# Edge blocks of a graph network padded to 128 slots, with their attributes split into high and low parts before they are scattered

## The chip, the cores and the metric

The kernel runs on one core of one Trainium2 chip. The metric is the device time of one execution in microseconds. Three runs of the kernel before took 3475.53, 3481.20 and 3485.67 us, a median of 3481.2 us.

## What is computed

A layer over a graph of 6250 nodes (256 features each) and 106250 edges (64 attributes each). A message-passing part and a linear attention both read the normalized x; their sum with x goes through a mixture of 8 experts. The change touches the message-passing part alone. Cut to it, the reference is:

```python
xn = _layernorm(x, axis=-1)
# _L0_gnn_ref(xn, stack([src, dst]), edge_attr_64, ...)
edge_in = jnp.concatenate([h[row], h[col], edge_attr], axis=-1)
msg = jax.nn.relu(edge_in @ W1.T + b1) @ W2.T + b2
agg = jax.ops.segment_sum(msg, row, num_segments=h.shape[0])
gx = agg @ W_ih.T + b_ih
gh = h @ W_hh.T + b_hh
```

The kernel splits W1 into the part for h[row] (table P), for h[col] (table Q, in DRAM as q_tab) and for the attributes (w1c), so that an edge's hidden vector is P[row] + Q[col] + attributes x w1c, and it sums the relu of that by row before it multiplies by W2 (folded into W_ih).

## The kernel before

The program is a row of stages, each of which ends before the next begins: prepare, nodes, edges, gru, routing, experts, combine.

**prepare** (L163). Every edge is given a slot in a list sorted by blocks of 128 source nodes (49 blocks). VectorE counts the edges of each block (L334), rounds each count up to a whole number of pairs, a pair being two tiles of 128 slots (L352 to L354), and computes every edge's slot (L372). The list lies in DRAM as sorted_d, one row of EW = 66 floats for each slot: 64 attributes, the destination, the row within the block. It has NG = 464 pairs whatever the input. SyncE first fills all of it with padding rows (L277), that is destination 0 and row -1, so that a padding slot gathers row 0 of q_tab and adds to nothing. Also on SyncE, x is read into x1_all (L280).

**nodes** (L398). The edges' rows are written to their slots in 83 batches of 10 x 128 edges, with two buffers `ea`. For a batch, SyncE loads the attributes (load_edges, L454) once the buffer's last scatters have landed; VectorE writes destination, row and slot numbers beside them (make_meta, L460), waiting only for those scatters; GpSimd waits for both and issues 10 indirect DMAs (scatter, L468). Between these calls each engine does the stage's other work, in the order in which the code is written:

- a first loop of 25 turns (L517, L599, L692, L768), two tiles of 128 nodes in each: VectorE's order for a tile is make_meta, then the work on P, h x W_hh and the softmax of q from L783 to L810, and after the second tile the next two tiles' normalized x (L774). SyncE's order for a tile is load_edges, the stores of xn, q and v, then of qs (L529) and gh (L531), each behind a wait for VectorE's or ScalarE's result. TensorE transposes the two xn tiles and does five products for each.
- two maxima over k on VectorE (L816), then a loop of MID = 7 turns of two batches each, beside the context product of the attention;
- a loop of LATE = 8 turns of two batches each, beside the attention's output (three double tiles in a turn), and a last batch.

**edges** (L878). The sorted list is worked off pair by pair, 8 pairs (RING) in a turn of a loop. SyncE loads four pairs at a time into one of two buffers `eb` (L928), once the gathers of the buffer's last four have landed. GpSimd issues two indirect gathers a pair, one for each tile, from q_tab into one of four slots `qg` (L949), each slot free when add_q of four pairs earlier is done. TensorE's order in a step is transposes(pair + 2), hidden(pair), summed(pair - 2) (L995 to L1005), and VectorE's is add_q(pair), low_parts(pair + 2), onehot(pair + 4), relu_low(pair - 1), add_s(pair - 2) (L1109 to L1121). Both read the blocks' numbers of a turn into registers at its head (L996, L1104). low_parts makes the low half of the attributes' two-part split, 64 by 256, from the transposed tile in PSUM. Summing a pair takes three products into one bank (L989 to L991): the first tile in two parts of the single-pass fp32r type, the second in full fp32; one VectorE addition then adds the bank to the block's sums (L1101).

## Time and profile before

| what | value |
| --- | --- |
| median of three runs | 3481.2 us |
| the profiled execution's own time | 3484.17 us |
| its span, first to last instruction | 3482.5 us |
| mean granted TensorE clock | 0.836 |
| busy: TensorE / VectorE / ScalarE / GpSimd | 70% / 62% / 36% / 55% |
| GpSimd's indirect scatters (L474) | 830, first at 226.3 us, last at 1298.2 us |
| GpSimd's indirect gathers (L949) | 928, first at 1311.1 us, last at 2513.4 us |

Busy shares are of the whole span, over stages with different limits, so they name no bound by themselves. GpSimd's DMA instructions are counted as busy while it makes their descriptors. The span plus 1.7 us gives the execution's own time. A row of the trace has the start of an instruction, its duration, its engine, its line and its tiles; in square brackets stands how long its engine sat idle before it and what ended that.

### The profile page before, as it was taken

To read this page: it belongs to the slowest core of one execution; us is meant where nothing else is said; L and a number is where in the kernel's file an instruction comes from. 1 tells how busy PE (TensorE), PEld (TensorE's weight loads), DVE (VectorE), ACT (ScalarE), POOL (GpSimd) and SP (SyncE) were. 2 spreads that over 40 slices of the span, in tenths; PEclk is the share of its full clock that TensorE was granted. 3 is DMA by queue.
4 is the path that set the end of the run, shared out by engine and by line. 5 is a ranking of instruction groups with operands and counts; after the bars stand their busy time and mean duration, and the time that the engine had idled before them with its cause. 6 is when DMAs were issued, how large, how long until landed. Compare 5 with 4: busy or idle time off the path is not lost. (4 is left out here: it accounts for less than half of the span.)

```text
span 3482.5 us, 57630 instructions
## 1 busy us (share of the span) xinstructions
PE 2434.9 (70%) x13175; PEld 1779.1 (51%) x13176; DVE 2172.1 (62%) x5049; ACT 1269.5 (36%) x3239; POOL 1924.0 (55%) x1968
## 2 busy tenths in 40 slices
PE   2017767667335447999999999999799970888880
PEld 1003333333224326777777777777544470777770
DVE  8984444444203337888888888888556653555654
ACT  1002111111224323454544545445356520655540
POOL 0037777777776777777777777777500006222215
PEclk7558878878556658999999999999899955999995
DMA  9614444444334534444444444444844422222215
GB/s 354 219 31 148 132 137 133 136 134 131 92 83 127 144 116 108 131 128 132 128 131 131 129 132 128 132 132 128 88 125 131 120 92 92 79 67 88 80 34 153
DMA packets 404084, 429.77 MB, mean 123 GB/s; under 512 B 155786, under 2 KB 324534, under 8 KB 403016
## 3 DMA queue, kind: packets, MB, share of 16 engines
q1 hardware_dynamic: 324887, 259.44, 24.2%
q0 software_dynamic: 79152, 169.80, 18.3%
q8 instruction: 20, 0.33, 0.0%
q14 instruction: 25, 0.20, 0.0%
HBM read 288.79 MB, written 147.67 MB: 125 GB/s over the span
## 5 line engine op out<-in xcount | busy, mean ns | idle before, releaser
L949 POOL DMA_INDIRECT qg<-q_tab,eb x928 | 902.5, 972 | 311.5 <-issue 214.2
L474 POOL DMA_INDIRECT sorted_d<-ea,slot_i x830 | 803.9, 969 | 271.7 <-issue 236.3
L1032 ACT ACTIVATE r_high<-hq 128x256 fp32r<-128x256 f32 x464 | 194.0, 418 | 607.0 <-DVE hq L1086 607.0
L1086 DVE TENSOR_TENSOR hq<-bank,qg 128x512 f32<-128x512 f32 x464 | 319.6, 689 | 151.7 <-DMA qg<-q_tab,eb 88.2
L978 PE MATMUL bank<-big_p,ohT 128*128 x1856 | 366.3, 279 | 0.0
L975 PE MATMUL bank<-w1c_high,eaT 128*128 128x256 f32 x928 | 340.0, 366 | 0.0
L964 PE MATMUL bank<-ident_r,onehots 128*128 128x128 f32 x928 | 263.3, 351 | 65.0 <-DVE onehots L1072 42.5
L464 DVE COPY ea<-dst_i 128x10 int32 (+1 forms) x83 | 14.8, 178 | 440.5 <-DMA sorted_d<-ea,slot_i 429.6
L991 PE MATMUL bank<-r_full,onehots 128*128 128x257 f32 x928 | 279.0, 382 | 0.0
L605 PE MATMUL bank<-ident,xn 128*128 128x128 f32 x100 | 27.3, 427 | 340.8 <-DVE xn L774 340.8
L976 PE MATMUL bank<-w1c_low,eaT 128*128 128x256 f32 x928 | 260.3, 281 | 0.0
L615 PE MATMUL bank<-fused_w,xnT 128*128 128x512 f32 x400 | 234.1, 739 | 34.9 <-ACT xnT L697 34.9
L980 PE MATMUL bank<-p,ohT 128*128 x928 | 254.1, 274 | 0.0
L989 PE MATMUL bank<-r_high,onehots 128*128 128x258 f32 x464 | 177.8, 383 | 91.0 <-DVE r_low L1092 89.7
L1072 DVE TENSOR_TENSOR onehots<-iota_f,eb 128x256 fp32r<-128x256 f32 x464 | 197.4, 426 | 27.3 <-DMA eb<-sorted_d 13.2
L965 PE MATMUL bank<-ident,eb 128*64 128x128 f32 x928 | 206.7, 274 | 0.0
L1078 DVE TENSOR_TENSOR eaT<-bank,eaT 64x256 fp32r<-64x256 f32 x464 | 193.8, 418 | 15.2 <-ACT eaT L1026 0.9
L1092 DVE SCALAR_TENSOR_TENSOR r_low<-hq,r_high 128x256 fp32r<-128x256 f32 x464 | 194.6, 419 | 0.2
L605 PEld LDWEIGHTS bank<-ident,xn 128*128 128x128 f32 x100 | 16.7, 201 | 347.8 <-issue 346.9
L1101 DVE TENSOR_TENSOR big_s<-big_s,bank 128x257 f32 x464 | 192.7, 415 | 1.8 <-PE bank L991 1.8
L1798 POOL DMA_DIRECT2D y_d<-y x64 | 35.0, 550 | 278.4 <-DVE y L1769 278.1
L1033 ACT ACTIVATE r_full<-hq 128x256 f32<-128x256 f32 x464 | 186.1, 401 | 0.0
(291 smaller groups left out, 6021.7 us busy)
## 6 DMA issues: line engine op xcount, KB each, us to landing
sorted_d<-big_s SPq DMA_DIRECT2D x116, 264.0 KB
eb<-sorted_d SPq DMA_DIRECT2D x116, 264.0 KB
ea<-in_edge_attr SPq DMA_DIRECT2D x83, 320.0 KB, 3.8
gh_d<-gh SPq DMA_DIRECT2D x50, 384.0 KB
ght<-gh_d SPq DMA_DIRECT2D x50, 384.0 KB, 3.1
incoming<-in_L_ffn_w SPq DMA_DIRECT2D x16, 1024.0 KB, 5.2
qg<-q_tab,eb POOLq DMA_INDIRECT x928
sorted_d<-ea,slot_i POOLq DMA_INDIRECT x830
```

The lines of the kernel that those rows point to most:

```text
L474: g.indirect_dma_start(out=s.sorted_d, out_offset=OFF(ap=slot_i[:, h, j:j + 1], axis=0), in_=ea[:, h, j, :], in_offset=None).then_inc(scat ...
L615: last = nc.tensor.matmul(s.bank[bank][:, 0:right.shape[2]], xnT[:, j, c, :], right[:, c, :], start=c == 0, stop=c == 1)
L949: g.indirect_dma_start(out=qg[:, q, j, :], out_offset=None, in_=s.q_tab, in_offset=OFF(ap=eb[:, c, n % LOAD, j, ED:ED + 1].bitcast(I32), a ...
L964: nc.tensor.transpose(bank[:, (2 + j) * P:(3 + j) * P].bitcast(F32R), onehots[:, n, j, :], ident_r[:, :])
L965: last = nc.tensor.transpose(bank[0:ED, j * P:(j + 1) * P], eb[:, c, n % LOAD, j, 0:ED], s.ident[:, :])
L975: nc.tensor.matmul(into, both, w1c_high[:, :], start=True, stop=False)
L976: nc.tensor.matmul(into, both, w1c_low[:, :], start=False, stop=False)
L978: nc.tensor.matmul(into, ohT[:, q, j, :], s.big_p[:, ds(block_of * 2 * H + part * H, H)], start=False, stop=False)
L980: last = nc.tensor.matmul(into, ohT[:, q, j, :], s.p3[:, ds(block_of * H, H)], start=False, stop=True)
L991: last = nc.tensor.matmul(into[:, 0:SW], onehots[:, n, 1, :].bitcast(F32), r_full[:, n % 4, :], start=False, stop=True)
L1072: v.tensor_tensor(onehots[:, n, :, :], s.iota_f[:, :].unsqueeze(1).to_broadcast([P, 2, P]), rows, ALU.is_equal).then_inc(oh_ok, 1)
L1086: v.tensor_tensor(hq[:, n % 4, :, :].rearrange("p j f -> p (j f)"), s.bank[2 + b][:, :], qg[:, q, :, :].rearrange("p j f -> p (j f)"), ALU ...
```

## The change

A tile, not a pair, becomes the unit of padding. Counts are rounded up to 128 and the list has NGT = 880 tiles, that is NG = 440 pairs; each tile has its own block number. The sum of each tile goes to a bank of its own by one full fp32 product (two a pair, of 257 columns), and VectorE adds each to its own block's sums, so add_s runs twice a pair; the banks for this come from the transposes, which keep two instead of four. The fp32r split of the relu (relu_low, r_high, r_low) goes.

The attributes are split into high and low parts when the rows are built: make_rows waits for the load of the attributes as well, rounds 128 x 640 values into the row's second 64 columns, writes destination, row and slot as before, waits for its own rounding and subtracts in place. A row has 130 floats now (520 bytes, 264 before), so scatters and loads move twice the bytes. low_parts goes; the transpose of a tile's attributes is of 128 x 128 (64 x 128 before) and is evacuated in one piece. GpSimd no longer waits for the load itself.

Instead of the whole list, only each block's last tile and the tiles behind the last block are filled, by two indirect DMAs of GpSimd in prepare, with 64 rows of padding from each partition; the numbers of these tiles come from the counts. Registers with block numbers are read twice in a turn of 8 pairs, by TensorE and VectorE. In nodes, some tiles now share memory with gh, with waits for gh's stores before they are used.

```diff
-PAIR = 2 * P
...
-NG = -(-((E + NB * (PAIR - 1)) // PAIR) // RING) * RING
-SLOTS = NG * PAIR
-PR = 8
-EW = ED + 2
+NGT = -(-((E + NB * (P - 1)) // P) // (2 * RING)) * 2 * RING
+NG = NGT // 2
+SLOTS = NGT * P
+PADROWS = P // 2
+EW = 2 * ED + 2
+AT_DST, AT_ROW = 2 * ED, 2 * ED + 1
...
+        padding = s.big_p[:, :].bitcast(F32)[:, 0:PADROWS * EW].rearrange("p (r w) -> p r w", w=EW)
...
-                ch.then(g.memset(prefill, 0.0))
-                ch.then(g.memset(prefill[:, :, EW - 1:EW], -1.0))
...
+                ch.then(g.memset(pad_tile[:, :], float(SLOTS)))
+                g.sem_inc(masks, 1)
+                ch.then(g.memset(padding, 0.0))
+                ch.then(g.memset(padding[:, :, AT_ROW:EW], -1.0))
+                g.wait_ge(pad_ok, 1)
+                apart(s, g)
+                for h in range(2):
+                    g.indirect_dma_start(out=s.sorted_d.rearrange("(k r) w -> k (r w)", r=PADROWS),
+                                         out_offset=OFF(ap=pad_i[:, h:h + 1], axis=0),
+                                         in_=padding.rearrange("p r w -> p (r w)"), in_offset=None,
+                                         bounds_check=SLOTS // PADROWS - 1, oob_is_err=False).then_inc(padded, 16)
+                g.wait_ge(padded, 32)
...
-                sorted_v = s.sorted_d.rearrange("(k p r) w -> k p r w", p=P, r=PR)
-                fills = SLOTS // (P * PR)
-                with sp.Fori(0, fills) as k:
-                    sp.dma_start(sorted_v[ds(k, 1)].rearrange("k p r w -> p (k r) w"), prefill).then_inc(pad_out, 16)
-                s.pads = 2 + NTX - REAL + fills
+                s.pads = 2 + NTX - REAL
                 sp.wait_ge(pad_out, 16 * s.pads)
+                sp.wait_ge(padded, 32)
...
+                v.tensor_copy(pad_tile[:, 0:NB], incl[:, :])
+                v.tensor_scalar(pad_tile[:, 64:64 + NB], s.iota_f[:, 1:NB + 1], incl[:, NB - 1:NB], None, ALU.add)
...
+                ch.mark(v.tensor_copy(inclT[:, :], s.bank[4][0:NB, 0:1]))
+                for h in range(2):
+                    ch.mark(v.tensor_scalar(pad_at[:, h:h + 1], s.bank[4][:, 0:1], 2.0, float(h - 2), ALU.mult, ALU.add))
+                ch.all_but(0)
+                ch.then(v.tensor_scalar(pad_at[:, :], pad_at[:, :], 0.0, None, ALU.max))
+                v.tensor_copy(pad_i[:, :], pad_at[:, :]).then_inc(pad_ok, 1)
...
+        def make_rows(v, h, turn):
+
+            v.wait_ge(ea_in[h], 16 * turn + 16)
             v.wait_ge(scattered[h], 16 * STEP * (turn + 1))
             cols = ds((2 * turn + h) * STEP, STEP)
-            v.tensor_copy(ea[:, h, :, ED:ED + 1].bitcast(I32).rearrange("p a b -> p (a b)"), s.dst_i[:, cols])
-            v.tensor_copy(ea[:, h, :, ED + 1:EW].rearrange("p a b -> p (a b)"), s.rowl[:, cols])
-            v.tensor_copy(slot_i[:, h, :], s.pos[:, cols]).then_inc(meta, 1)
+            v.tensor_copy(ea[:, h, :, ED:2 * ED].bitcast(F32R), ea[:, h, :, 0:ED]).then_inc(high_made, 1)
+            v.tensor_copy(ea[:, h, :, AT_DST:AT_ROW].bitcast(I32).rearrange("p a b -> p (a b)"), s.dst_i[:, cols])
+            v.tensor_copy(ea[:, h, :, AT_ROW:EW].rearrange("p a b -> p (a b)"), s.rowl[:, cols])
+            v.tensor_copy(slot_i[:, h, :], s.pos[:, cols])
+            v.wait_ge(high_made, 2 * turn + h + 1)
+            v.tensor_tensor(ea[:, h, :, 0:ED].bitcast(F32R), ea[:, h, :, 0:ED], ea[:, h, :, ED:2 * ED], ALU.subtract).then_inc(meta, 1)
...
-            g.wait_ge(ea_in[h], 16 * turn + 16)
...
+                        make_rows(v, j, i + 1)
...
+        r_full = sb("r_full", [P, 4, 2, SW])
...
-        TR_BANKS = (0, 1, 4, 5)
-        src_v = s.sorted_d.rearrange("(k g p j) w -> k p g (j w)", g=LOAD, p=P, j=2)
+        TR_BANKS, S_BANKS = (0, 1), ((4, 5), (6, 7))
+        src_v = s.sorted_d.rearrange("(k g p) w -> k p g w", g=2 * LOAD, p=P)
...
-                    sp.dma_start(eb[:, c, :, :, :].rearrange("p g j w -> p g (j w)"),
+                    sp.dma_start(eb[:, c, :, :, :].rearrange("p g j w -> p (g j) w"),
...
-                        last = nc.tensor.transpose(bank[0:ED, j * P:(j + 1) * P], eb[:, c, n % LOAD, j, 0:ED], s.ident[:, :])
+                        last = nc.tensor.transpose(bank[:, j * P:(j + 1) * P], eb[:, c, n % LOAD, j, 0:2 * ED], s.ident[:, :])
...
-                    pe.wait_ge(rl_ok, pair + 1)
-                    pe.wait_ge(s_ok, pair + 1)
-                    into = s.bank[6 + b]
-                    nc.tensor.matmul(into[:, 0:SW + 1], onehots[:, n, 0, :], r_high[:, n % 4, :], start=True, stop=False)
-                    nc.tensor.matmul(into[:, 0:H], onehots[:, n, 0, :], r_low[:, n % 4, :], start=False, stop=False)
-                    last = nc.tensor.matmul(into[:, 0:SW], onehots[:, n, 1, :].bitcast(F32), r_full[:, n % 4, :],
-                                            start=False, stop=True)
+                    pe.wait_ge(r_ok, pair + 3)
+                    pe.wait_ge(s_ok, 2 * pair + 2)
+                    for j in range(2):
+                        last = nc.tensor.matmul(s.bank[S_BANKS[n % 2][j]][:, 0:SW], onehots[:, n, j, :].bitcast(F32),
+                                                r_full[:, n % 4, j, :], start=True, stop=True)
...
+                def load_blocks(pair):
+                    _, blk = nc.values_load_multi_w_load_instructions(
+                        s.blk_i[0:1, ds(2 * pair, 2 * LOAD)], engines=(mybir.EngineType.PE,), min_val=0, max_val=NB - 1,
+                        skip_runtime_bounds_check_because="the table is capped at the last block")
+                    return blk
...
+                        if n % LOAD == 0:
+                            blk = load_blocks(pair)
...
-                    nc.scalar.copy(eaT[0:ED, q, :], bank[0:ED, 0:2 * P]).then_inc(t_ok, 1)
+                    nc.scalar.copy(eaT[:, q, :, :], bank[:, 0:2 * P].rearrange("p (j n) -> p j n", j=2)).then_inc(t_ok, 1)
...
-                    nc.scalar.activation(r_high[:, n % 4, 0:H], hq[:, n % 4, 0, :], ACT.Relu)
-                    nc.scalar.activation(r_full[:, n % 4, 0:H], hq[:, n % 4, 1, :], ACT.Relu).then_inc(r_ok, 1)
-
-                act.wait_ge(r_one, 2)
+                    nc.scalar.activation(r_full[:, n % 4, :, 0:H], hq[:, n % 4, :, :], ACT.Relu).then_inc(r_ok, 1)
...
-                def low_parts(pair, n):
-                    q = n % 4
-                    v.wait_ge(t_ok, pair + 3)
-                    v.tensor_tensor(eaT[ED:P, q, :], s.bank[TR_BANKS[q]][0:ED, 0:2 * P], eaT[0:ED, q, :].bitcast(F32),
-                                    ALU.subtract).then_inc(low_ok, 1)
...
-                def relu_low(pair, n):
-                    b = n % 2
-                    v.wait_ge(r_ok, pair + 3)
-                    v.scalar_tensor_tensor(out=r_low[:, n % 4, :], in0=hq[:, n % 4, 0, :], scalar=0.0,
-                                           in1=r_high[:, n % 4, 0:H].bitcast(F32), op0=ALU.max,
-                                           op1=ALU.subtract).then_inc(rl_ok, 1)
-
-                def add_s(pair, n, block_of):
-                    b = n % 2
+                def add_s(pair, n, j, block_of):
...
+                    v.wait_ge(s_ok, 2 * pair + j + 4)
+                    rows = s.big_s[:, ds(block_of[j] * SW, SW)]
+                    v.tensor_tensor(rows, rows, s.bank[S_BANKS[n % 2][j]][:, 0:SW], ALU.add).then_inc(s_ok, 1)
...
+                        if n % LOAD == 0:
+                            blk = load_blocks(0 if first and n == 0 else pair - 2)
+                        k = 2 * (n - 2 if first and n < LOAD else n % LOAD)
+                        of = blk[k:k + 2]
+                        if summing:
+                            add_s(pair - 2, (n - 2) % RING, 0, of)
                         add_q(pair, n, 64 * i + 32 * (n // 4) + 32)
-                        if not (last and n >= RING - 2):
-                            low_parts(pair + 2, (n + 2) % RING)
                         if not (last and n >= RING - 4):
                             onehot(pair + 4, (n + 4) % RING, 16 * (i + (n + 4) // RING) + 16)
-                        if not (first and n == 0):
-                            relu_low(pair - 1, (n - 1) % RING)
-                        if not (first and n < 2):
-                            add_s(pair - 2, (n - 2) % RING, blk[n - 2] if first else blk[n])
+                        if summing:
+                            add_s(pair - 2, (n - 2) % RING, 1, of)
...
```

## Rows read from the trace of the kernel before

**Rows 1.** Stretches (edges, its tail, nodes' first loop): length, busy PE, PEld, DVE, ACT, POOL

```profile
1322.00:2436.00 1114.00, 1024.91 (x7908) 847.59 (x7908) 955.01 (x2195) 553.59 (x1759) 846.15 (x879) 1.00 0.47 130
2436.00:2528.00 92.00, 66.78 (x446) 53.29 (x445) 54.78 (x126) 31.16 (x98) 45.60 (x48) 0.89 0.82 86
293.00:870.00 577.00, 393.72 (x1190) 214.90 (x1188) 262.93 (x768) 107.47 (x248) 439.48 (x452) 0.81 0.43 134
```

**Rows 2.** Groups of instructions by line: GpSimd's gathers, VectorE's addition of sums

```profile
L949 POOL DMA_INDIRECT qg<-q_tab,eb x928 | 902.5, 972 | 311.5 <-issue 214.2 <-DVE hq L1086 70.2 <-DMA eb<-sorted_d 27.2
...
L1101 DVE TENSOR_TENSOR big_s<-big_s,bank 128x257 f32 x464 | 192.7, 415 | 1.8 <-PE bank L991 1.8
```

**Rows 3.** VectorE in order of time, end of nodes' first loop

```profile
849.68 0.42 DVE L810 TENSOR_TENSOR qs<-qe,qred 128x256 f32<-128x256 f32 x1
...
856.48 0.18 DVE L464 COPY ea<-dst_i 128x10 int32 x1 [5.38 <-DMA sorted_d<-ea,slot_i]
...
857.23 0.42 DVE L783 TENSOR_TENSOR pf<-bank,b1b 128x256 f32<-128x256 f32 x1 [0.36 <-PE bank L615]
...
863.73 0.42 DVE L810 TENSOR_TENSOR qs<-qe,qred 128x256 f32<-128x256 f32 x1
...
869.63 0.42 DVE L783 TENSOR_TENSOR pf<-bank,b1b 128x256 f32<-128x256 f32 x1
...
875.28 0.42 DVE L810 TENSOR_TENSOR qs<-qe,qred 128x256 f32<-128x256 f32 x1
...
889.33 0.16 DVE L818 TENSOR_SCALAR kmax<-kmax 128x2 f32<-128x2 f32 x1
```

**Rows 4.** VectorE, SyncE at a tile's end; landing of edge loads: all, one at 281.7

```profile
260.16 0.42 DVE L810 TENSOR_TENSOR qs<-qe,qred 128x256 f32<-128x256 f32 x1
...
261.16 0.33 SPq L531 DMA_DIRECT2D gh_d<-gh  x1
262.15 0.41 SPq L458 DMA_DIRECT2D ea<-in_edge_attr  x1
...
ea<-in_edge_attr SPq DMA_DIRECT2D x83, 320.0 KB, 3.8
...
DMA to landing us min/median/max: 4.3/4.3/4.3
```

**Rows 5.** Groups by line: scatters in 300 to 850 and 900 to 1045 us

```profile
L474 POOL DMA_INDIRECT sorted_d<-ea,slot_i x431 | 419.8, 974 | 131.4 <-issue 124.4 <-DMA ea<-in_edge_attr 7.0
...
L474 POOL DMA_INDIRECT sorted_d<-ea,slot_i x115 | 110.1, 957 | 35.1 <-issue 32.6 <-DMA ea<-in_edge_attr 2.4
```

**Rows 6.** In order of time, start of edges

```profile
1310.05 10.77 DVE L1054 MEMSET big_s<- 128x12850 f32 x1 [26.87 <-issue]
1311.12 10.72 POOL L949 DMA_INDIRECT qg<-q_tab,eb  x1 [10.77 <-DMA eb<-sorted_d]
```

**Rows 7.** TensorE in order of time, edges, across the head of a turn

```profile
1830.43 0.60 PE L991 MATMUL bank<-r_full,onehots 128*128 128x257 f32 x2
1831.45 0.28 PE L964 MATMUL bank<-ident_r,onehots 128*128 128x128 f32 x1 [0.42 <-issue]
...
1833.13 0.28 PE L990 MATMUL bank<-r_low,onehots 128*128 128x256 f32 x1
1833.25 0.60 PE L991 MATMUL bank<-r_full,onehots 128*128 128x257 f32 x2
1833.50 0.41 PE L964 MATMUL bank<-ident_r,onehots 128*128 128x128 f32 x1
```

**Rows 8.** Groups by line: TensorE's weight loads for transposes, of 64 and 128 columns

```profile
L965 PEld LDWEIGHTS bank<-ident,eb 128*64 128x64 f32 x928 | 103.7, 112 | 30.9 <-issue 0.8
...
L1182 PEld LDWEIGHTS bank<-ident,sums 128*128 128x128 f32 x100 | 10.0, 140 | 18.7 <-ACT sums L1211 10.3 <-issue 8.3
```

**Rows 9.** GpSimd in order of time, the tail of edges

```profile
2436.11 0.94 POOL L949 DMA_INDIRECT qg<-q_tab,eb  x1 [0.30 <-DVE hq L1086]
...
2513.38 0.95 POOL L949 DMA_INDIRECT qg<-q_tab,eb  x1 [0.30 <-issue]
```

More of the change, by code:

```diff
@@ L185, in prepare @@
         cnt = sb("cnt", [P, NB])
-        pairs_i = sb("pairs_i", [P, NB], I32)
-        pairs = sb("pairs", [P, NB])
+        tiles_i = sb("tiles_i", [P, NB], I32)
+        tiles = sb("tiles", [P, NB])
+        pad_tile = sb("pad_tile", [P, P])
+        pad_at = sb("pad_at", [P, 2])
+        pad_i = sb("pad_i", [P, 2], I32)
         incl = sb("incl", [P, NB])
@@ L307, in _ @@
                 pe.wait_ge(incl_ok, 1)
-                nc.tensor.matmul(s.bank[4][0:NB, 0:1], incl[0:1, :], s.ones[0:1, 0:1], start=True,
+                nc.tensor.matmul(s.bank[4][:, 0:1], pad_tile[0:1, :], s.ones[0:1, 0:1], start=True,
                                  stop=True).then_inc(inclT_mm, 1)
                 pe.wait_ge(ind_ok, 1)
-                nc.tensor.matmul(s.bank[4][0:1, 0:NG], s.ones[0:NB, 0:1], iota_g[0:NB, :], start=True,
-                                 stop=True).then_inc(blk_mm, 1)
+                for k, lo in enumerate(range(0, NGT, 512)):
+                    hi = min(lo + 512, NGT)
+                    last = nc.tensor.matmul(s.bank[5 + k][0:1, 0:hi - lo], s.ones[0:NB, 0:1], iota_g[0:NB, lo:hi],
+                                            start=True, stop=True)
+                last.then_inc(blk_mm, 1)
             @block.scalar
@@ L355, in _ @@
-                ch.then(v.tensor_tensor_scan(incl[:, :], s.ones[:, 0:NB], pairs[:, :], 0.0, ALU.mult, ALU.add))
-                v.tensor_tensor(carry[:, :], incl[:, :], pairs[:, :], ALU.subtract).then_inc(incl_ok, 1)
+                ch.then(v.tensor_scalar(tiles_i[:, :], s.bank[4][:, 0:NB], float(P - 1), None, ALU.add))
+                ch.then(v.tensor_scalar(tiles_i[:, :], tiles_i[:, :], P.bit_length() - 1, None, ALU.arith_shift_right))
+                ch.then(v.tensor_copy(tiles[:, :], tiles_i[:, :]))
@@ L1130, in _ @@
                 turn(NG // RING - 1, False, True)
-                relu_low(NG - 1, RING - 1)
-                blk = load_blocks(NG - 2, 2)
+                blk = load_blocks(NG - LOAD)
                 for k in range(2):
-                    add_s(NG - 2 + k, RING - 2 + k, blk[k])
+                    for j in range(2):
+                        add_s(NG - 2 + k, RING - 2 + k, j, blk[2 * (k + 2):2 * (k + 2) + 2])
 def gru(nc, s, a):
```

133 lines of the change are left out of this document (59 added, 74 removed).

## The prediction

> **What bounds the kernel now.** I read the busy time by stretches first, then the groups by line, then the instructions in order of time around the two stages that the change touches. In both GpSimd sets the pace, though it is nowhere near fully "busy": the profile shows its DMA instruction at 0.96 us and then a fixed 0.3 us without a cause but "issue". In the edges stage 879 gathers fill 1114 us, 1.267 us each, so a pair of two takes 2.535 us and the 464 pairs most of the stage [rows 1, 2]. TensorE and VectorE have 92% and 86% in that stretch, so they are close behind. In nodes' first loop 452 scatters take 577 us [rows 1]: 1.277 us each, 25.53 us for a turn of two batches. VectorE works 263 us of it; what it does between is visible at 856.48, 5.38 us of waiting for a buffer's scatters [rows 3]. The reader is to see that this wait is VectorE's only reserve in the loop. A third thing is the tail of edges: from the 881st gather at 2436.11 to the 928th at 2513.38 the 47 steps take 77.3 us, 1.64 each, while DMA's share doubles from 0.47 to 0.82 [rows 1, 9]. The input has 440 pairs with edges in them, so these are the 24 pairs of padding, whose slots all gather row 0.
>
> **The change, part by part.**
>
> *Fewer gathers.* The input has 854 tiles with edges, behind which stand 26 of padding. At GpSimd's pace 880 gathers become 854: 26 x 1.267 = 33 us less. The padding tail goes from 48 gathers to 26; by the share of 77.3 us it takes 42, and since a load of `eb` has twice the bytes there, among slow DMAs, I give 2 us back: 33 us less.
>
> *TensorE in edges.* It can take the 33 us away again. Ends of instructions give its step: the first transpose ends at 1831.45 + 0.28 = 1831.73, that of the next step at 1833.50 + 0.41 = 1833.91, so 2.18 us when nothing makes it wait [rows 7]. The full fp32 product lasts from 1833.41 to 1833.85, 0.44; the fp32r product ahead of it takes 0.12, from one start to the next. An fp32 product in place of two such ones: +0.20. The attributes' transpose loads 128 columns instead of 64, 0.140 against 0.112 us [rows 8]; two a pair, of which the product beside it hides some: 0 to 0.06, 0.03 taken. That is 2.41 us. At a turn's head the transposes' end comes at 1831.73 and the product before ended at 1831.03, 0.70 instead of 0.06: reading the registers and the jump cost 0.64 [rows 7]. The registers are now read twice in a turn; the second time has no jump, so it costs between 0 and 0.64, 0.3 taken. A turn of 8 pairs: 8 x 2.41 + 0.64 + 0.3 = 20.2 us, 2.53 a pair, level with GpSimd's 2.535. Two rates so close disturb each other; I take 2.55. 427 pairs x 2.55 = 1089 against 880 x 1.267 = 1115: the 33 us shrink to 26. Low bound 2.535 (1082), high bound 2.66: +0.12 for the transposes, should all their longer load be exposed, and 0.64 twice.
>
> *VectorE and ScalarE in edges.* low_parts and relu_low go, a second add_s of 0.415 comes [rows 2]. VectorE, close behind before, gets a reserve; nothing waits for that, so it is worth nothing. ScalarE has half its time free. The `eb` load of 532 KB instead of 264 lands some 2 us later (264 KB more at the stretch's 130 GB/s [rows 1]); GpSimd needs it four pairs later, VectorE's onehot waits for it, and add_s and the next add_q stand behind that onehot. With VectorE's new reserve: nothing.
>
> *make_rows in nodes' first loop.* This is the added wait, and I cost it most closely. Before, VectorE wrote the numbers while the load was under way. Now it stands before its tile's work until the load has landed; and SyncE issues this load only after it has stored the tile before, which VectorE has just made. So the steps lie in one chain: qs ends at 260.58, gh's store follows at 261.16, the load at 262.15, that is 1.57 us [rows 4]; the landing takes 3.8 at the median and 4.3 close behind the stores [rows 4], 4.0 taken; 0.1 to wake. Then the rounding of 128 x 640 values, the three small copies and the subtraction. No row has that size: 415 ns for 257 columns gives 1.03 us for 640 columns, the memset's 10.77 us for 12850 gives 0.54 [rows 2, 6]. I take 0.4 for the rounding (one operand; bounds 0.35 and 1.03), 0.8 for the subtraction and 0.25 between, 1.45 to the next instruction. Sum 7.12 us. An odd tile's work from L783 at 869.63 to the end of qs at 875.70 is 6.07: 13.19. An even tile waits for TensorE anyway, 7.13 us from 850.10 to 857.23, and then works 6.92 to 864.15: 14.05 [rows 3]. A turn is 27.24 against 25.53, 1.71 more; over 24 turns 41 us. Bounds: 0.6 (a landing of 3.8, 0.3 less for the stores, 0.1 for make_rows, each twice) and 3.0 (4.3, and a rounding near its upper bound). VectorE's reserve of 5.4 us has gone into the 4.1 of load and 1.57 of SyncE, and GpSimd has to wait.
>
> *The loop's ends.* The first make_rows and the remainder's rows stand before nodes' first statistics: +3. After the last tile VectorE has the maxima, 875.70 to 889.49 or 13.8 us [rows 3], before the next make_rows: 6.07 + 13.8 + 1.45 = 21.3 from one batch's rows to the next, against GpSimd's 12.77 for a batch: +8.6, which the reserve hid before. In the 33 later batches VectorE has little else or works three double tiles a turn; rows are ready some 7 us after a buffer's scatters landed and wanted at 12.7: hidden. One pause of GpSimd in the middle grows by 1.
>
> *The rounding copy beside GpSimd.* At 1311.12 a gather takes 10.72 us instead of 0.95, beside a memset of 10.77 on VectorE that starts at 1310.05 [rows 6]: some VectorE operations stop GpSimd's descriptors. In the first loop, with several copies a batch, scatters take 974 ns, later 957 [rows 5]: 0.17 us a batch. For one longer copy I take 0.1 in 33 batches: +3. The Trainium skill ("SBUF — State Buffer", two separate sides) says that an fp32 copy from SBUF to SBUF locks GpSimd out of descriptor writing for its whole length. By that rule the price would be the copy's own length in every batch, some 10 us more in all; rows 6 agree with it for the memset, rows 5 show far less for short copies.
>
> *prepare.* The filling of 116 DMAs lay beside VectorE's counting and frees nothing on the path. Some ten small VectorE operations and wider tables come: +2.5. GpSimd's memset of the padding and its two DMAs lie beside the counting, with VectorE busy until 220 us; without that cover their 4.9 MB would cost 38 us at 130 GB/s.
>
> *Sum.* Nodes 41 + 3 + 8.6 + 1 + 3 = 57; prepare 2.5; edges -26 - 33 = -59. In all +0.5 on 3484.2 us, the profiled execution's own time, which stands 3 us above the median: 3482 on the median's basis. 0.3% (10 us) is about what a measurement can tell from no change.
>
> **The rivals.**
> 1. *The chain in nodes nearly fits.* If landing, stores and arithmetic are at their lower bounds, a turn is longer by 0.6 or less and the start and the maxima find a reserve again: nodes +27 instead of +57, 3452 us. For it: the median landing of 3.8 and VectorE's short operations. Against: the chain passes three engines and each joint costs something. Chance 0.28.
> 2. *TensorE becomes the bound in edges, slower.* At 2.66 us a pair, 427 x 2.66 = 1136, 47 more: 3529. It decides from 2.535 on; each 0.01 above is 4.3 us. For it: 92% busy and +10% of work. Against: the transposes' weight loads differ by 0.03 only. Chance 0.2.
> 3. *A longer chain in nodes, slower.* At 3.0 us a turn the loop takes 31 us more, 3513. For it: the rounding may run at the rate of the addition, and GpSimd's lock delays it. Chance 0.14.
> 4. *The tail does not shorten with the padding*, because the end of the stage and not row 0 slows the last 48 gathers: then 22 more of them run at 1.64 instead of 1.27, 8 us, and the loads add some: 3492. Against: the slow stretch begins at the first padding pair. Chance 0.04.
>
> **How the numbers follow.** The forecast, both terms nearly cancelling, has 0.34; its own range is 3466 to 3498. Below 3471 lie rival 1 and a little of the forecast: faster 0.34. Above 3491: rivals 2 and 3 and a little of the forecast: slower 0.36. Between: 0.30. The range 3440 to 3526 takes in rival 1 with a better TensorE, rival 3, and half of rival 2.
>
> **What would show it.** In the first loop VectorE should wait for the edge load, not for scatters, some 4 us a tile; turns of about 27.2 us; GpSimd's idle time before L474 up by some 50 us, of it 8 to 9 in one piece beside the maxima. In edges 880 gathers at 1.27 to 1.28 us; a tail of about 42 us. TensorE waiting for nothing would show rival 2, a first loop with GpSimd at 1.277 us a scatter would show rival 1. A saving of much more than 59 us in edges, or turns under 26 us, would make the forecast wrong.

## The result, and the profile after

The changed kernel takes 3457.8 us, the median of four runs (3456.7 to 3459.0); the kernel before took 3479.4 beside it. The ratio is 0.9936 with a 95% interval of 0.9919 to 0.9954: 22 us faster, where 3482 and no change were forecast. The profiled execution took 3456.7 us, span 3455.0, against 3484.2 and 3482.5. Its difference of 27.5 us is what the table splits; each figure is the difference of two starts of instructions in the two traces.

| stretch | before | after | difference | forecast |
| --- | --- | --- | --- | --- |
| start to first scatter | 226.3 | 235.5 | +9.2 | +2.5, and with the first rows +5.5 |
| first scatter to first of the 4th batch | 40.7 | 44.0 | +3.3 | in the line above |
| 4th to 52nd batch (24 turns) | 614.0 | 645.4 | +31.4 | +41 |
| 52nd to 53rd batch (the maxima) | 12.6 | 20.9 | +8.3 | +8.6 |
| 53rd batch to last scatter | 404.6 | 410.0 | +5.4 | +4 |
| last scatter to first gather | 12.9 | 13.8 | +0.8 | 0 |
| gathers of tiles with edges | 1125.0 | 1080.8 | -44.2 | -26 |
| gathers of padding | 77.3 | 42.2 | -35.1 | -33 |
| last gather to the next stage | 15.5 | 10.4 | -5.1 | 0 |
| the rest | 953.6 | 952.1 | -1.5 | 0 |

Up to the last scatter the sum is +57.6 where +59 was forecast; behind it, -85 where -59 was. Nearly the whole error lies in edges.

The windows first, of the kernel after, in the columns of [rows 1]: edges, its tail, nodes' first loop.

```profile
1380.00:2450.00 1070.00, 1038.23 (x7668) 887.14 (x7668) 728.77 (x1699) 496.60 (x1281) 810.47 (x853) 0.99 0.56 157
2450.00:2502.90 52.90, 41.11 (x252) 33.80 (x252) 26.34 (x61) 15.86 (x39) 24.80 (x27) 0.87 0.77 88
293.00:870.00 577.00, 385.58 (x1133) 208.41 (x1132) 290.64 (x809) 102.61 (x237) 421.91 (x430) 0.77 0.50 152
```

In edges 853 gathers take 1070 us, 1.254 each instead of 1.267, though TensorE is at 97% now. VectorE has fallen from 86% to 68%. In the loop GpSimd does 430 scatters in the time in which it did 452. The groups by line of the same kernel, which answer to [rows 2]:

```profile
L977 POOL DMA_INDIRECT qg<-q_tab,eb x880 | 845.4, 961 | 290.1 <-issue 227.2
L1109 DVE TENSOR_TENSOR big_s<-big_s,bank 128x257 f32 x880 | 369.1, 419 | 271.7 <-PE bank L1016 257.4
L490 DVE CAST ea<-ea 128x640 fp32r<-128x640 f32 x83 | 42.2, 508 | 453.8 <-DMA ea<-in_edge_attr 449.0
```

L490 is the rounding in make_rows. It takes 0.51 us (0.4 had been taken), and before it VectorE waits 449 us for edge loads, 5.4 a batch. In order of time, VectorE and SyncE in one turn of nodes' first loop, which answers to [rows 3, 4]:

```profile
613.20 0.49 DVE L490 CAST ea<-ea 128x640 fp32r<-128x640 f32 x1 [4.35 <-DMA ea<-in_edge_attr]
...
613.83 0.82 DVE L495 TENSOR_TENSOR ea<-ea 128x640 fp32r<-128x640 f32 x1
...
614.98 0.42 DVE L814 TENSOR_TENSOR pf<-bank,b1b 128x256 f32<-128x256 f32 x1 [0.33 <-PE bank L642]
...
618.95 0.38 SPq L553 DMA_DIRECT2D v_d<-vt  x1
...
621.70 0.43 DVE L841 TENSOR_TENSOR qs<-qe,qred 128x256 f32<-128x256 f32 x1
622.15 0.33 SPq L555 DMA_DIRECT2D qs_d<-qs  x1
...
622.67 0.33 SPq L557 DMA_DIRECT2D gh_d<-gh  x1
623.27 0.41 SPq L483 DMA_DIRECT2D ea<-in_edge_attr  x1
...
627.45 0.49 DVE L490 CAST ea<-ea 128x640 fp32r<-128x640 f32 x1 [5.32 <-DMA ea<-in_edge_attr]
```

The forecast's chain can be read link by link: qs ends at 622.13, the load is issued at 623.27, VectorE has it at 627.45, and the rows cost 1.78 to the next instruction, 0.33 of them a wait for TensorE. The chain closes on itself, 14.25 us here and some 12.7 for the odd tile. Over 24 turns the mean is 26.89 us against 25.58. At the maxima, GpSimd:

```profile
936.23 0.95 POOL L502 DMA_INDIRECT sorted_d<-ea,slot_i  x1 [0.30 <-issue]
945.79 1.36 POOL L502 DMA_INDIRECT sorted_d<-ea,slot_i  x1 [8.61 <-DVE ea L495]
```

One pause of 8.6 us, where 8.6 stood in the sum. The beginning of the program shows something that did not:

```profile
4.71 7.03 POOL L243 MEMSET big_p<- 128x8320 f32 x1 [0.15 <-POOL pad_tile L241]
5.33 6.85 DVE L344 TENSOR_SCALAR tmp_i<-src_i 128x831 int32<-128x831 int32 x1 [5.19 <-DMA dst_i<-in_dst]
```

VectorE's first instruction lasts 6.85 us and ends 0.4 behind GpSimd's memset of the padding rows; the same instruction took 0.59 before. The tail, GpSimd and VectorE, answers to [rows 9]:

```profile
2450.38 0.94 POOL L977 DMA_INDIRECT qg<-q_tab,eb  x1 [0.30 <-issue]
...
2492.53 0.95 POOL L977 DMA_INDIRECT qg<-q_tab,eb  x1 [0.30 <-issue]
...
2502.93 0.27 DVE L1250 MEMSET degT<- 2x256 f32 x1 [0.59 <-PEq L943]
```

The first of these is the 855th gather, the first without an edge: 25 steps in 42.15 us, 1.69 each. The third is the next stage's first instruction.

### The profile page after: what moved, and what is told of

It reads as the page before. It is cut to its first block and busy times, and to the rows that moved or that the text cites. A ratio compares the mean times of both kernels' runs of the same rounds, so it can differ in the third digit from the quotient of the medians.

```text
span 3455.0 us, 56820 instructions
## 1 busy us (share of the span) xinstructions
PE 2427.9 (70%) x12745; PEld 1797.2 (52%) x12746; DVE 2006.0 (58%) x4659; ACT 1196.0 (35%) x2703; POOL 1886.8 (55%) x1922
## 5 line engine op out<-in xcount | busy, mean ns | idle before, releaser
L977 POOL DMA_INDIRECT qg<-q_tab,eb x880 | 845.4, 961 | 290.1 <-issue 227.2
L1109 DVE TENSOR_TENSOR big_s<-big_s,bank 128x257 f32 x880 | 369.1, 419 | 271.7 <-PE bank L1016 257.4
L1061 ACT ACTIVATE r_full<-hq 128x512 f32<-128x512 f32 x440 | 277.8, 631 | 605.9 <-DVE hq L1102 605.9
L1016 PE MATMUL bank<-r_full,onehots 128*128 128x257 f32 x1760 | 458.7, 383 | 0.9 <-ACT r_full L1061 0.9
L1016 PEld LDWEIGHTS bank<-r_full,onehots 128*128 128x128 f32 x1760 | 303.1, 192 | 30.6 <-ACT r_full L1061 1.6
L490 DVE CAST ea<-ea 128x640 fp32r<-128x640 f32 x83 | 42.2, 508 | 453.8 <-DMA ea<-in_edge_attr 449.0
L994 PE MATMUL bank<-ident,eb 128*128 128x128 f32 x880 | 201.9, 281 | 0.0
L993 PEld LDWEIGHTS bank<-ident_r,onehots 128*128 128x128 f32 x880 | 125.6, 143 | 130.7 <-ACT eaT L1056 55.8
L642 PEld LDWEIGHTS bank<-fused_w,xnT 128*128 128x128 f32 x400 | 96.2, 253 | 153.9 <-issue 109.1
L1003 PEld LDWEIGHTS bank<-w1c_high,eaT 128*128 128x128 f32 x880 | 170.2, 193 | 5.3
```

Of the source, the lines that this page charges most:

```text
L642: last = nc.tensor.matmul(s.bank[bank][:, 0:right.shape[2]], xnT[:, j, c, :], right[:, c, :], start=c == 0, stop=c == 1)
L977: g.indirect_dma_start(out=qg[:, q, j, :], out_offset=None, in_=s.q_tab, in_offset=OFF(ap=eb[:, c, n % LOAD, j, AT_DST:AT_ROW].bitcast(I32 ...
L993: nc.tensor.transpose(bank[:, (2 + j) * P:(3 + j) * P].bitcast(F32R), onehots[:, n, j, :], ident_r[:, :])
L1003: nc.tensor.matmul(into, eaT[:, q, j, :], w1c_high[:, :], start=True, stop=False)
L1016: last = nc.tensor.matmul(s.bank[S_BANKS[n % 2][j]][:, 0:SW], onehots[:, n, j, :].bitcast(F32), r_full[:, n % 4, j, :], start=True, stop=True)
L1061: nc.scalar.activation(r_full[:, n % 4, :, 0:H], hq[:, n % 4, :, :], ACT.Relu).then_inc(r_ok, 1)
```

## The experiments

Each time stands as the ratio to the kernel before in the same series, with its interval. The changed kernel's own is 0.9936; a hundredth is 35 us.

**1. TensorE's reserve.** Was the forecast's 2.53 us a pair for TensorE its true pace?

```diff
+                        nc.tensor.matmul(s.bank[S_BANKS[n % 2][j]][:, 0:H], onehots[:, n, j, :], w1c_high[:, :],
+                                         start=True, stop=True)
                         last = nc.tensor.matmul(s.bank[S_BANKS[n % 2][j]][:, 0:SW], onehots[:, n, j, :].bitcast(F32),
```

> The changed kernel with two more fp32r products of 128 x 256 per pair on TensorE in edges, each into the bank that the full fp32 product behind it starts anew, so the outputs stay; 0.12 us each, 0.24 a pair. It measures TensorE's reserve beside GpSimd's pace of 2.51 us a pair. The trace of the changed kernel has steps of 2.38 and 2.26 us within half a turn and heads of 2.57 upward, some 2.40 a pair without waits. Theory (TensorE has 0.1 us a pair in reserve): 2.64 a pair, 427 x 2.64 = 1127 against 1072, edges +50 to +60 us, total 3508 to 3520, TensorE waiting for next to nothing. By the prediction's figure for TensorE, 2.53 a pair without the added products, it would be 2.77: 427 x 2.77 = 1183, edges +110, total 3568.

Ratio 1.0072 (1.0049 to 1.0094), 3499.9 us. The stretch 1500 to 2400 us of this kernel, by windows:

```profile
1500.00:2400.00 900.00, 900.00 (x6884) 798.93 (x6882) 580.82 (x1377) 400.52 (x1032) 681.96 (x689) 1.00 0.52 151
```

And in order of time the first transpose of five steps in a row:

```profile
2001.13 0.41 PE L993 MATMUL bank<-ident_r,onehots 128*128 128x128 f32 x1
...
2003.74 0.41 PE L993 MATMUL bank<-ident_r,onehots 128*128 128x128 f32 x1
...
2006.36 0.41 PE L993 MATMUL bank<-ident_r,onehots 128*128 128x128 f32 x1
...
2008.98 0.41 PE L993 MATMUL bank<-ident_r,onehots 128*128 128x128 f32 x1
...
2011.60 0.41 PE L993 MATMUL bank<-ident_r,onehots 128*128 128x128 f32 x1
```

By the windows TensorE is busy in all 900 us. Every step is 2.60 to 2.63 us: 75 in a row from 1900 to 2100, with some 18 reads of the registers and 9 ends of a turn among them. None of these shows. So reading registers and the jump cost TensorE nothing while it has work queued. The changed kernel's own step, where nothing makes TensorE wait, by the same instruction, and that instruction's line in its page:

```profile
2002.50 0.41 PE L993 MATMUL bank<-ident_r,onehots 128*128 128x128 f32 x1
...
2004.88 0.41 PE L993 MATMUL bank<-ident_r,onehots 128*128 128x128 f32 x1
...
2007.26 0.41 PE L993 MATMUL bank<-ident_r,onehots 128*128 128x128 f32 x1
...
L993 PE MATMUL bank<-ident_r,onehots 128*128 128x128 f32 x880 | 249.0, 347 | 83.6 <-DVE onehots L1094 80.7
```

That is 2.38 us, so the added products cost 2.615 - 2.38 = 0.24, as assumed, and the reserve against GpSimd's 2.51 is 0.13. TensorE gives this reserve away in two steps of each turn, of 2.96 and 3.01 us on average, in which it waits for onehot; the six others take 2.26 to 2.40. GpSimd's idle time before a gather stays 0.30 us, so these waits do not touch the pace. With the added products the real tiles take 1124.4 us, near the theory's 1127; the loss is 44 and the total below the 3508 to 3520 expected, because those of the changed kernel take 1080.8 and not 1072.

**2. One more VectorE instruction with all operands in SBUF**, the kind that relu_low was.

```diff
+                    v.scalar_tensor_tensor(out=spare[:, n % 4, :], in0=w1c_high[:, :].bitcast(F32), scalar=0.0,
+                                           in1=w1c_low[:, :].bitcast(F32), op0=ALU.max, op1=ALU.subtract)
```

> The changed kernel with one more VectorE instruction per pair in edges, of the kind that the change took away: both operands and the result in SBUF, 128 x 256, 0.42 us, put behind onehot; it reads two constant tiles and its result is not used, so outputs stay. VectorE waits some 0.68 us a pair there, so it has room for it. Theory: gathers ran at 1.255 us instead of 1.266 because a gather whose descriptors are being written while VectorE works SBUF to SBUF is lengthened (85 of 869 gathers over 1.0 us before, 20 of 836 after), and relu_low was one of two such instructions. Then the lengthened gathers return to some 80 to 100, the pace to 1.262 to 1.27, and the time is 6 to 13 us above the changed kernel's 3457.8: 3464 to 3471. Rival: the pace came from something else (fewer TensorE waits, lighter DMA): time unchanged within 3 us, gathers over 1.0 us stay near 20. Second rival: VectorE has less room than it looks and the stage slows by its 0.33 us a pair: 440 x 0.33 = 145 us at most.

Ratio 0.9984 (0.9974 to 0.9993), 3475.0 us: 17 more than the changed kernel. 79 of 846 gathers last over 1.0 us, the pace is 1.268, the real tiles take 1092.1 us instead of 1080.8. That is the theory's 11; another 7 of the profiled execution lie behind edges, where nothing was changed, and stay unexplained. With them the total lies 4 above the theory's range.

**3. The same instruction with its first operand in PSUM.**

```diff
+                    v.scalar_tensor_tensor(out=spare[:, n % 4, :], in0=s.bank[2 + b][:, 0:H], scalar=0.0,
+                                           in1=w1c_low[:, :].bitcast(F32), op0=ALU.max, op1=ALU.subtract)
                     v.tensor_tensor(hq[:, n % 4, :, :].rearrange("p j f -> p (j f)"), s.bank[2 + b][:, :],
```

> The changed kernel with one more VectorE instruction per pair in edges as in the run with the SBUF operation (128 x 256, result into a spare tile, second operand in SBUF), but with its first operand in PSUM, ahead of add_q. Theory (only VectorE instructions whose operands are all in SBUF lengthen a gather): gathers over 1.0 us stay at 15 to 35 of 846, pace 1.253 to 1.258, the stage's real part 1080 to 1084 us, total 3456 to 3461. Rival (any further VectorE instruction does it, by its access to SBUF or by coming late with qg's slots): 60 or more long gathers, pace over 1.262, total 3464 or more.

Ratio 0.9971 (0.9959 to 0.9983), 3468.0 us, 68 long gathers, pace 1.265: the rival's numbers. Yet the rows, GpSimd and VectorE in order of time, speak against its reason:

```profile
1740.34 0.41 DVE L1095 TENSOR_TENSOR onehots<-iota_f,eb 128x256 fp32r<-128x256 f32 x1
1740.41 1.16 POOL L978 DMA_INDIRECT qg<-q_tab,eb  x1 [0.30 <-issue]
...
1741.87 0.95 POOL L978 DMA_INDIRECT qg<-q_tab,eb  x1 [0.30 <-issue]
1741.92 0.42 DVE L1103 SCALAR_TENSOR_TENSOR spare<-bank,w1c_low 128x256 fp32r<-128x256 f32 x1
```

The long gather starts while onehot runs, whose two inputs are in SBUF; the one beside the added instruction is short. So it is for all 68: onehot was under way 0.1 us into each of them, the added instruction into none, but into some 30% of the short ones. What the added instruction did was to move onehot in time: it was under way 0.1 us into 132 of the 846 gathers, and into 54 in the changed kernel.

**4. The same instructions in another order.**

```diff
+                        if not (last and n >= RING - 4):
+                            onehot(pair + 4, (n + 4) % RING, 16 * (i + (n + 4) // RING) + 16)
                         if summing:
                             add_s(pair - 2, (n - 2) % RING, 0, of)
                         add_q(pair, n, 64 * i + 32 * (n // 4) + 32)
-                        if not (last and n >= RING - 4):
-                            onehot(pair + 4, (n + 4) % RING, 16 * (i + (n + 4) // RING) + 16)
```

> The changed kernel with the same VectorE instructions in edges in another order: onehot ahead of the first add_s and of add_q instead of between add_q and the second add_s. So far six layouts that share the changed kernel's edges show 16 to 28 gathers over 1.0 us, the three with the old one 48 to 86, and two with an added instruction 79 and 68, in both of which onehot was under way at the start of nearly each long gather. Theory (a gather is lengthened when an instruction with all operands in SBUF is under way as it starts, and how often that happens is set by where the order puts onehot against add_q, whose end lets GpSimd go on): the number moves although no work is added: either over 45 (pace 1.26 or more, total 3463 to 3475) or close to none (pace 1.250 to 1.252, total 3452 to 3456). Rival (the number depends on the amount of VectorE's work and not on its order): 15 to 30 long gathers, pace 1.254 to 1.257, total 3456 to 3460.

Ratio 0.9954 (0.9938 to 0.9971), 3462.1 us: 45 long gathers, pace 1.262, real tiles 1086.5. No work was added and the number doubled, though it lies at the edge of what the theory asked, and the total 1 us below it. The trace of experiment 1, where VectorE got no work either, says it louder: 345 of 846 gathers last over 1.0 us, and onehot was under way 0.1 us into every one.

**5. The padding alone.** First the kernel before with a list of 440 pairs, which serves this input only.

```diff
-NG = -(-((E + NB * (PAIR - 1)) // PAIR) // RING) * RING
+NG = 440
```

> The kernel before with a list of 440 pairs instead of 464: no padding pairs behind the last block, and with that fewer filling DMAs in prepare; this holds for the shown input alone, which has exactly 440 pairs with edges. It does one part of the change alone, and has as many gathers as the changed kernel. Theory (the slow tail is the padding, whose slots all gather row 0): the 77 us of the 48 last gathers vanish whole, the stage ends some 15 us behind its last gather or earlier, edges is 77 to 82 us shorter, 3479 - 80 = 3399, gathers at 1.266 to the end. Rival (the end of the stage slows the last gathers, whatever they read): the last 48 real gathers run at 1.6, so only 48 x 1.27 = 61 us vanish: 3418.

Ratio 0.9768 (0.9745 to 0.9792), 3396.9 us. The real tiles take 1123.0 us, 8.6 more end the stage. That is 81 us below before, and 58 below the changed kernel. Of the 58, 44 are the changed kernel's own tail, 42.2 us of gathers and an end that is 1.8 longer, which a list without padding at its end would spare it too. The 14 left are what the change costs apart from the padding behind the last block: 58 more up to the last scatter, 44 less in the real tiles. Next the changed kernel with the padding rows' destinations spread, and the kernel before with nothing but that. In the first, both halves of a tile get the same 64 destinations, so a row is read by two slots and not, as expected below, by one.

```diff
+                ch.then(g.iota(padding[:, :, AT_DST:AT_ROW].bitcast(I32).rearrange("p a b -> p (a b)"),
+                               pattern=[[97, PADROWS]], base=0, channel_multiplier=1))
```

> The changed kernel with the padding rows' destinations spread: 97 x row + partition instead of 0, so that no two of a tile's 128 slots gather the same row. Theory (the last gathers are slow because all slots read one row of the table): the 25 steps behind the last real tile take 1.25 us each, 31.3 instead of 42.1, the last edge loads land as usual, stage end 10 to 14 us earlier; total 3443 to 3448. Rival (the tail is slow for another reason, such as the end of the pipeline): tail gathers stay at 41 to 42 us, total 3457.

```diff
+                ch.then(g.iota(prefill[:, :, ED:ED + 1].bitcast(I32).rearrange("p a b -> p (a b)"),
+                               pattern=[[768, PR]], base=0, channel_multiplier=1))
```

> The kernel before with nothing of the change, only the destinations of its padding rows spread (768 x row in the group of eight + partition) instead of 0. Theory (all that is slow in the tail is that every slot reads row 0): the 47 steps behind the 881st gather take 1.26 us each, 59 instead of 77.3, and the stage ends some 8 us behind its last gather instead of 15.5: 25 us less, total 3453 to 3458, as much as the whole change. Rival: before, the padding also lies in the real blocks' last pairs and elsewhere, and 24 pairs of loads in a row are slow too: tail above 65 us, total above 3463.

Ratios 0.9890 (0.9873 to 0.9906) and 0.9916 (0.9900 to 0.9933). GpSimd's first and last gather of the tail in the changed kernel with its padding spread:

```profile
2445.71 0.95 POOL L979 DMA_INDIRECT qg<-q_tab,eb  x1 [0.30 <-issue]
...
2477.13 0.95 POOL L979 DMA_INDIRECT qg<-q_tab,eb  x1 [0.30 <-issue]
```

And in the kernel before with its padding spread:

```profile
2428.49 0.95 POOL L951 DMA_INDIRECT qg<-q_tab,eb  x1 [0.30 <-DVE hq L1088]
...
2487.81 0.95 POOL L951 DMA_INDIRECT qg<-q_tab,eb  x1 [0.30 <-issue]
```

Tail steps are at 1.26 us: 31.4 us for 25 and 59.3 for 47, and the stage ends 7.2 and 6.9 us behind its last gather instead of 10.4 and 15.5. Nothing else slowed the tail than that all 128 slots of a tile read the same row. That one instruction makes the kernel before 29 us faster, more than the whole change. Both totals lie below their ranges, by 5 and 4 us. In the changed kernel the ratio gives 16 us, of which the trace shows 14 in the tail and the stage's end; its nodes' turn is 26.72 too, against 26.89, as it is in experiments 1, 3 and 4, which do not touch nodes, while in 2 and 7 it is 26.88. What sets these 4 us over the loop is not known.

**6. Nodes' chain.** SyncE's load moved ahead of two stores.

```diff
-                        load_edges(sp, j, i + 1)
...
                         sp.dma_start(s.v_d[one].rearrange("t p f -> p (t f)"), vt[:, j, :]).then_inc(qv_st[j], 16)
+                        load_edges(sp, 1 - j, i + 1 + j)
                         sp.wait_ge(qs_ok, t + 3)
```

> The changed kernel with SyncE's load of edge attributes for a tile issued behind the store of v of the tile before, ahead of the stores of qs and gh, in nodes' first loop (and the first such load of the middle loop with it). Theory (a closed chain of qs, SyncE's two stores, load, landing, rows): the load is issued some 3.7 us earlier, VectorE no longer waits for it longest, GpSimd's 12.8 us a batch sets the pace again: a turn from 26.89 to 25.7, -28 us in the loop, gaps between batches 1.3 us instead of 1.9, total 3424 to 3432. Rival: the turn is longer because VectorE's own work has grown and the doubled bytes slow the landings; the order of SyncE's work moves only where it waits: turn over 26.5, total above 3448.

Ratio 0.9833 (0.9814 to 0.9851), 3421.0 us. That is 3 us below the range expected. Its trace has turns of 25.70 us, and 1.26 from the start of a batch's last scatter to the next batch's first, as between any two scatters. SyncE and VectorE in order of time:

```profile
611.41 0.41 SPq L483 DMA_DIRECT2D ea<-in_edge_attr  x1
611.91 0.57 SPq L556 DMA_DIRECT2D qs_d<-qs  x1
612.66 0.33 SPq L558 DMA_DIRECT2D gh_d<-gh  x1
...
615.28 0.49 DVE L490 CAST ea<-ea 128x640 fp32r<-128x640 f32 x1 [4.77 <-DMA ea<-in_edge_attr]
```

VectorE still waits 4 to 5 us for each load, but inside GpSimd's batch, and GpSimd waits for nothing. The batch at the maxima falls from 20.9 to 15.6 as well. Then the rows made as before the change, without the split, of the same 520 bytes:

```diff
+            g.wait_ge(ea_in[h], 16 * turn + 16)
...
-            v.wait_ge(ea_in[h], 16 * turn + 16)
-            v.tensor_copy(ea[:, h, :, ED:2 * ED].bitcast(F32R), ea[:, h, :, 0:ED]).then_inc(high_made, 1)
...
-            v.tensor_tensor(ea[:, h, :, 0:ED].bitcast(F32R), ea[:, h, :, 0:ED], ea[:, h, :, ED:2 * ED], ALU.subtract).then_inc(meta, 1)
```

> The changed kernel with rows made as before the change: the attributes are neither rounded nor split (the low half's columns stay zero and the full value goes where the split's first part stood, so this leaves the split out), VectorE does not wait for the load, GpSimd does; the rows keep 520 bytes. Theory (the nodes stage is longer by the wait and the arithmetic, not by the bytes): turn 25.6 us, the batch at the maxima 12.7, last scatter at some 1305 to 1308 instead of 1355.8, total 3407 to 3411. Rival (the doubled bytes slow scatters and landings): turn above 26.2 or the later batches still 0.1 to 0.3 us longer than before, total above 3420.

Ratio 0.9806 (0.979 to 0.9823), 3409.0 us: turn 25.60, maxima 12.6, last scatter at 1307.5. The doubled bytes cost nodes' loops nothing; wait and arithmetic are all of it.

**7. The memset.** ScalarE writes the padding rows instead of GpSimd.

```diff
-                ch.then(g.memset(padding, 0.0))
-                ch.then(g.memset(padding[:, :, AT_ROW:EW], -1.0))
...
+                nc.scalar.copy(padding[:, :, 0:AT_ROW], s.zerob[:, 0:1].unsqueeze(1).to_broadcast([P, PADROWS, AT_ROW]))
+                nc.scalar.mul(padding[:, :, AT_ROW:EW], s.ones[:, 0:PADROWS].unsqueeze(2), -1.0).then_inc(pad_rows, 1)
```

> The changed kernel with the padding rows written by ScalarE behind its folds in prepare, instead of by GpSimd's 7.03 us memset. Theory: VectorE's first instruction, 6.85 us instead of 0.59, was held off by that memset; with it gone the counting starts 6.3 us (5.6 by the first count) earlier and the first scatter comes at about 229.8 instead of 235.5, total 3451 to 3453. Rival: VectorE's first instruction is long for another reason (it waits for a semaphore within its time): it stays at 6.8 us and the total at 3457.

Ratio 0.9914 (0.9895 to 0.9932), 3451.8 us, first scatter at 229.1. VectorE's first instruction in it:

```profile
5.24 0.59 DVE L346 TENSOR_SCALAR tmp_i<-src_i 128x831 int32<-128x831 int32 x1 [5.09 <-DMA dst_i<-in_dst]
```

**8. All of it**: the early load, ScalarE's fill, the spread destinations, and one batch's rows made ahead of the maxima.

```diff
+                make_rows(v, 0, 1 + NT // 2)
                 v.wait_ge(k_ok, NT + 1)
...
-                with v.Fori(0, MID) as i:
-                    for h in range(2):
-                        make_rows(v, h, i + 1 + NT // 2)
+                with v.Fori(0, MID - 1) as i:
+                    make_rows(v, 1, i + 1 + NT // 2)
+                    make_rows(v, 0, i + 2 + NT // 2)
+                make_rows(v, 1, MID + NT // 2)
```

> The changed kernel with the early load, the padding rows filled by ScalarE, the spread destinations, and the middle loop's first batch of rows made before the two maxima. If the parts add up: 3421 (early load) - 6 (fill) - 11 (spread) - 2 (maxima: 15.6 to 13.5) = 3400 to 3405. Rival: they overlap, most likely because the first rows wait longer for their load once the counting ends earlier: 3405 to 3412.

Ratio 0.9740 (0.9724 to 0.9757), 3387.7 us: 68 below the changed kernel, and it holds for any input. Of this kernel nodes' first loop and the tail, by windows:

```profile
293.00:870.00 577.00, 396.04 (x1179) 214.74 (x1178) 307.21 (x862) 108.60 (x250) 439.19 (x453) 0.80 0.50 160
...
2399.00:2438.00 39.00, 35.27 (x252) 29.62 (x251) 26.06 (x62) 15.87 (x39) 24.89 (x27) 1.00 0.42 119
```

GpSimd does 453 scatters in the loop's 577 us, one more than in [rows 1], and the DMA share of the tail falls from 0.77 to 0.42. The turn is 25.57, the batch at the maxima 12.7. The expected 3400 to 3405 was too high by 12: the spread alone is worth 16 and not 11, and 5 are the difference between two series in the kernel before. The parts' ratios add up to 0.9765, and 3 us at the maxima make it 0.9757, the upper end of the interval.

## Why the prediction was wrong

On the profiled execution +0.5 us was forecast and -27.5 measured. Up to the last scatter the sum came out, partly by luck; in edges it missed 25 us, and the forecast's own sign of being wrong, a saving of much more than 59 us there, came true: it was 84. Two steps of the prediction failed in edges, the price of TensorE's register reads and GpSimd's pace as a floor.

*TensorE in edges: this step failed.* The forecast read the 0.64 us between [rows 7]'s products and the transposes behind them as the cost of reading registers and jumping, added 0.3 for the second read, and so put TensorE at 2.53 us a pair, level with GpSimd; it let the two disturb each other, took 2.55, and so took 7 us off the gain. Experiment 1 shows reads and jump at nothing. The Trainium skill ("Advanced Engine Details and Errata", Engine Queue Depths) gives TensorE a queue of 64 instructions on this chip. With work queued, the reads can run ahead of the engine, and the even steps of 2.60 to 2.63 agree. In [rows 7] less may have been queued, for 3 us before the gap TensorE had waited for VectorE:

```profile
1827.91 0.19 PEld L989 LDWEIGHTS bank<-r_high,onehots 128*128 128x128 f32 x1 [0.25 <-DVE r_low L1092]
```

So the gap is no measure of TensorE's pace where TensorE is the bound; how much of it was the reads is not shown. The step's arithmetic without them was near, 2.41 forecast and 2.38 measured.

*GpSimd's pace: taken as a fixed floor, and it was not.* The forecast's low bound was GpSimd's old pace of 2.535 us a pair; 2.51 was measured, 0.0112 us a gather less once the stage's first gathers are left out, or 9.5 us. All of it is the gathers' own duration; the 0.30 us between them stayed. [Rows 2]'s mean of 972 ns hides what it is made of: most gathers take 0.945, and in the trace before 86 of 872 take over 1.0; in that after 20 of 846. The traces name the reason: a gather lasts longer only when a VectorE instruction with both inputs in SBUF is under way as it starts (not each time: in the trace after at 20 of 54), and the order of VectorE's work sets how often. In all thirteen traces such an instruction, onehot, relu_low or the one added in experiment 2, was under way 0.1 us into all but one of 875 long gathers. The Trainium skill ("SBUF — State Buffer", Who interferes with whom) says that such an instruction contends with a GpSimd instruction that reads SBUF, and one with at most one SBUF input doesn't; experiment 3's rows agree. By its word the loser blocks fully, which would make a gather longer by up to the 0.42 of onehot; here it was by 0.1 to 0.25. The same section of the Trainium skill infers that such an instruction leaves free the interface that descriptor writing needs. No trace here splits a gather into its parts. The numbers are steady within a layout: six programs with the changed kernel's edges have 16 to 28 long gathers, three with the old 48 to 86. In the trace before, some 50 of the long gathers began beside relu_low and the others beside onehot. That relu_low's removal alone brought 86 down to 20 isn't shown, since experiments 3 and 4 reach 68 and 45 without it.

Of the 18 us missed in the real tiles, 7 were TensorE's, 9.5 the pace, and 1.5 lie in the stage's first gathers. Of the tail, 42 us was forecast and 42.15 measured; the 2 us set aside for the larger loads did not come. But the 5.1 us by which the stage ends sooner behind its last gather were not in the sum: they are the row-0 gathers' too, as experiment 5 shows.

*Nodes: the chain was right, its size 1.31 us a turn instead of 1.71.* The stores to the load took 1.14 behind an even tile and 1.51 behind an odd one, not 1.57 each. Experiment 6 confirms the place, SyncE's order. So rival 1, whose turn was 0.6, was further off than the forecast, and so was rival 3; that the time came within 6 us of rival 1's 3452 is chance. The maxima came to 8.3 for 8.6.

*The rounding copy beside GpSimd.* The 29 batches from the 53rd on, without the pause in the middle, took 6.3 us more, against 3; the pause is 0.9 shorter, where 1 more was forecast. With rounding and subtraction left out (experiment 6) these batches are 5.6 us shorter, 0.14 a batch at first and 0.24 later: some 0.2 a batch, twice the 0.1 taken. By the rule weighed in the prediction it would be the copy's own length, 0.5 a batch: the runs lie between, nearer to the 0.1.

*prepare: a cover that was a lock.* The forecast let GpSimd's memset lie beside the counting. It held VectorE's first instruction for 6.3 us, 5.65 of them left at the first count, and experiment 7 gives back 6.5 by the first scatter and 8 by the ratio. The same section of the Trainium skill names a single-input instruction of that kind as one that may take the shared pair, with the loser blocked fully; here 6.85 for 0.59 agrees. The other operations cost 2.8 (first scatter at 229.1 in experiment 7, 226.3 before), 2.5 forecast. This error and that of the turn, +6 and -10, partly cancelled: that 57.6 us stand beside 59 is in part luck.

*Rival 2* had TensorE as the bound from 2.535 on. That point is near the mark: experiment 1's 2.615 is on the far side and costs what it says. The changed kernel stays 0.13 us a pair short of the bound. *Rival 4*, a tail that does not shorten, is out with the 42.15 us.

## What to carry to other kernels

Ask of padding where it reads: one row for all is dear, and a spread costs one instruction. A gap beside register reads and a jump is their cost only if the engine has work queued there; read it in a stretch where that engine is the bound. A new wait is worth the most attention where its releaser stands late in another engine's program order: here moving one issue ahead of two stores gave back 36 us.

## What the runs showed of the hardware

- 128 descriptors that read one row of 1 KB: the gathers follow each other at 1.64 and 1.69 us and the DMA share is 0.8; with the destinations spread 1.26, share 0.42 to 0.50.
- A GpSimd memset of 7.03 us held an int32 VectorE instruction of 0.59 us for 6.85; ScalarE's copy of nearly the same size, 7.06 us, lengthened none of VectorE's instructions beside it.
- A VectorE memset of 10.77 us held the first gather: in all thirteen traces it ends 1.0 us behind the memset, and lasts 8.5 to 10.8 us where most take 0.945.
- Scatters of 520 bytes a row last as long as those of 264: 0.975 us and 0.974 in the first loop without the split, at turns of 25.60 and 25.58.
